# Attention loop of a text and image embedding kernel: TensorE's work put in order of its matmuls' tile shape, and VectorE's steps reordered with it

### What does this kernel compute?

```python
def _L0_attn_ref(x, w_qkv, b_qkv, w_proj, ...):          # 8 heads of 8
    qkv = (x @ w_qkv.T + b_qkv).reshape(b, n, 3, h, hd).transpose(2, 0, 3, 1, 4)
    q, k, v = (qkv[0], qkv[1], qkv[2])
    qgr, _ = jnp.linalg.qr(q)
    kgr, _ = jnp.linalg.qr(k)
    attn_grass = jnp.einsum('bhnd,bhmd->bhnm', qgr, kgr) ** 2 * grassman_scale
    dots = jnp.einsum('bhnd,bhmd->bhnm', q, k)
    attn_eucl = dots * scale
    attn_riem = dots ** 2 * riem_scale
    a = jnp.concatenate([attn_eucl, attn_riem, attn_grass], axis=1)   # 24 channels
    ...                                                               # batch norm: scale and shift
    a = jnp.einsum('oc,bcnm->bonm', conv_w, a) + conv_b[None, :, None, None]
    a = jax.nn.softmax(a, axis=-1)
    out = jnp.einsum('bhnm,bhmd->bhnd', a, v)
    return out.transpose(0, 2, 1, 3).reshape(b, n, c) @ w_proj.T + b_proj
...
h = h + _L0_attn_ref(_layernorm(h, axis=-1), ...)
h = h + _L0_ffn_ref(_layernorm(h, axis=-1), ...)
```

### Which lines change?

TensorE's slot is put in another order, so that matmuls of one tile shape follow each other. With the tile of each group in brackets:

- before: dots0 [64*128], values' product [128*64], dots1 [64*128], sums [128*64], queries and keys [128*128], dots2 [64*128], t1 [128*128], linear0 [64*128], mixed0 [64*64], dots3 [64*128], mixed1 [64*64], t2, v and p [128*128], dots4 [64*128], projection [128*128], linear1 [64*128], mixed2 [64*64], q2 [128*64], dots5 [64*128], mixed3 [64*64], turned values and t4a [128*128], linear2 [64*128], mixed4 and mixed5 [64*64], turned values and router [128*128];
- after: dots0, queries and keys, linear0, dots1 [64*128], values' product [128*64], t1 [128*128], sums [128*64], dots2 [64*128], mixed0 [64*64], t2, v and p [128*128], dots3, linear1, dots4 [64*128], mixed1 and q2 [64*64], dots5, linear2 [64*128], turned values, t4a and projection [128*128], mixed2 [64*64], turned values and router [128*128]. A mixed group is now what were two.

The queries and keys are computed with tiles of 64 rows, one per sample of the pair; their input comes through a new tile `x_a`, filled by a DMA from `hn_t` for each pair. q2 also has 64 rows. The maxima are spread over the 8 keys of a head by a `tensor_reduce` with maximum over one element, where a `tensor_copy` stood. VectorE's order was: reciprocal and output, maxima and spread, scores0, subtraction, residual and moments, normalised rows, scores1 and fold, copies of the turned rows, scores2 and the rest of the fold, router. It becomes: normalised rows, maxima and spread, scores0, subtraction, reciprocal and output, scores1 and fold, copies of the turned rows, residual and moments, scores2 and the rest of the fold, router. The t4a transposes go to bank 7 instead of bank 4. ScalarE's copies and squares follow TensorE's order.

```diff
+        x_a = [two([N]) for _ in range(2)]
...
+            if b1:
+                dve.wait_ge(ev("t1_done"), s)
...
+                dve.wait_ge(ev("mn_done"), s)
+                for c in range(2):
+                    nc.vector.tensor_reduce(mnx[:, :, c], mn.unsqueeze(3).unsqueeze(4).to_broadcast([P, 2, H, 8, 1]), AX.X,
+                                            ALU.max)
+                    ins = nc.vector.tensor_reduce(
+                        mnx5[:, c], mn5.unsqueeze(2).unsqueeze(3).to_broadcast([2 * TOK, H, 8, 1]), AX.X, ALU.max)
+                ins.then_inc(ev("mn_ready"), 1)
+            scores(0)
+            if b1:
+                dve.wait_ge(ev("t2_done"), s)
+                for b in range(2):
+                    nc.vector.tensor_tensor(ll[p1][:, b], ll[p1][:, b],
+                                            bank[7][:, b * N:b * N + N].unsqueeze(1).to_broadcast([P, TILES, N]),
+                                            ALU.subtract).then_inc(ev("sub_done"), 1)
...
-            if b1:
-                dve.wait_ge(ev("t1_done"), s)
...
-                                        AX.XY, ALU.max).then_inc(ev("mn_done"), 1)
-                dve.wait_ge(ev("mn_done"), s)
-                for c in range(2):
-                    nc.vector.tensor_copy(mnx[:, :, c], mn.unsqueeze(3).to_broadcast([P, 2, H, 8]))
-                    ins = nc.vector.tensor_copy(mnx5[:, c], mn5.unsqueeze(2).to_broadcast([2 * TOK, H, 8]))
-                ins.then_inc(ev("mn_ready"), 1)
-            scores(0)
...
-                dve.wait_ge(ev("t2_done"), s)
+            scores(1)
+            if a:
...
+            def stage(t, par):
+                if isinstance(t, int):
+                    sp.wait_ge(ev("hn_t_ready"), PAIRS)
+                need(sp, ev("qk_pair_mm"), t - 1)
+                sp.dma_start(x_a[par].unsqueeze(1), hn_t[:, bass.ds(t, 1), :]).then_inc(ev(f"x_loaded{par}"), 16)
+            slots(sp, 0, 2, PAIRS, PAIRS, 2, stage)
...
-                act.wait_ge(ev("q_mm"), t + 1)
+                act.wait_ge(ev("qk_pair_mm"), t + 1)
...
-                nc.scalar.activation(qq[par].rearrange("p a b -> p (a b)"), bank[6][:, 0:2 * N], ACT.Identity,
-                                     bias=b_qkv[:, 0:1]).then_inc(ev("q_copied"), 1)
+                nc.scalar.activation(qq[par], psum[:, 5:7, 0:N], ACT.Identity, bias=b_qkv[:, 0:1]).then_inc(ev("q_copied"), 1)
...
                 later = prep and not (isinstance(t1, int) and t1 == 0)
                 if a:
                     squares(0)
-                    squares(1)
                 if later:
                     copy_q(t1, p1)
                 if a:
-                    squares(2)
+                    squares(1)
                 if later:
                     copy_k(t1, p1)
                 if a:
-                    squares(3)
+                    squares(2)
                 if prep:
...
                 if a:
-                    squares(4)
+                    squares(3)
                 if b1:
                     exponents(0)
+                if a:
+                    squares(4)
...
-            def queries_keys(s, t1):
-
+            def queries_keys(s, t1, p1):
+
+                pe.wait_ge(ev(f"x_loaded{p1}"), 8 * (t1 - p1) + 16)
                 need(pe, ev("q2_ready"), t1)
                 need(pe, ev("vt_copied"), NVT * s)
-                for o, w, done in ((bank[6], wq_dup, "q_mm"), (bank[5], wk_dup, "k_mm")):
+                for i, w in enumerate((wq_dup, wk_dup)):
                     for b in range(2):
-                        ins = mm(o[:, b * N:b * N + N], w[:, b, :],
-                                 hn_t[:, bass.ds(t1, 1), :].rearrange("p a b -> p (a b)"), start=True, stop=True)
-                    ins.then_inc(ev(done), 1)
+                        half = slice(b * D, b * D + D)
+                        ins = mm(bank[5 + b][:, i * N:i * N + N], w[half, b, :],
+                                 x_a[p1][half, :], start=True, stop=True)
+                ins.then_inc(ev("qk_pair_mm"), 1)
...
-                def mixed(i):
-
-                    j, k = divmod(i, 2)
-                    if k == 0:
-                        pe.wait_ge(ev("sq_done"), STEPS * s + i + 2)
-                        need(pe, ev("scores_out"), RUNS * s + j)
-                        if j == 0:
-                            pe.wait_ge(ev("lin_ready"), s + 1)
-                        for x in range(RUN):
-                            lo = (RUN * j + x) * P
+                def linear(j):
+
+                    need(pe, ev("scores_out"), RUNS * s + j)
+                    if j == 0:
+                        pe.wait_ge(ev("lin_ready"), s + 1)
+                    for x in range(RUN):
+                        lo = (RUN * j + x) * P
+                        for b in range(2):
+                            half = slice(b * D, b * D + D)
+                            mm(bank[2 + b][:, x * N:x * N + N],
+                               linb[u][half].rearrange("p s o k -> p (s o k)")[:, lo:lo + P],
+                               qq[u][half, b, :], start=x == 0, stop=False)
+
+                def mixed(j):
+
+
+                    for k in range(2):
+                        for c in range(2):
+                            half, other = slice(c * D, c * D + D), slice(D - c * D, P - c * D)
                             for b in range(2):
-                                half = slice(b * D, b * D + D)
-                                mm(bank[2 + b][:, x * N:x * N + N],
-                                   linb[u][half].rearrange("p s o k -> p (s o k)")[:, lo:lo + P],
-                                   qq[u][half, b, :], start=x == 0, stop=False)
-                    for c in range(2):
-                        half, other = slice(c * D, c * D + D), slice(D - c * D, P - c * D)
-                        for b in range(2):
-                            x = (b + k) % 2
-                            ins = mm(bank[2 + b][other if b else half, 0:W], mix[half, x, :], sq[b][(u + j) % 2][half, x, :],
-                                     start=False, stop=k == 1)
-                    if k:
-                        ins.then_inc(ev("lg_done"), 1)
+                                x = (b + k) % 2
+                                ins = mm(bank[2 + b][other if b else half, 0:W], mix[half, x, :],
+                                         sq[b][(u + j) % 2][half, x, :], start=False, stop=k == 1)
+                    ins.then_inc(ev("lg_done"), 1)
 
                 def turn_values(r):
...
                         pe.wait_ge(ev("vbt_ready"), s + 1)
-                    if r == 1 and prep:
-                        pe.wait_ge(ev("q2_ready"), t1 + 1)
+                        if prep:
+                            pe.wait_ge(ev("q2_ready"), t1 + 1)
+                    if r == 1:
+                        pe.wait_ge(ev("sq_done"), STEPS * s + STEPS)
...
                 if a:
                     dots(0)
+                if prep and not (isinstance(s, int) and s == -1):
+                    queries_keys(s, t1, p1)
+                if a:
+                    linear(0)
+                    dots(1)
                 if b2:
                     pe.wait_ge(ev("exp_done"), 2 * (s - 1))
                     pe.wait_ge(ev("vt_copied"), NVT * (s - 1))
-                    need(pe, ev("hs2_ready"), s - 3)
+                    need(pe, ev("h_added"), s - 2)
...
-                if a:
-                    dots(1)
-                if b2:
-                    pe.wait_ge(ev("es_ready"), s - 1)
-                    for b in range(2):
-                        ins = mm(bank[4][b * D:b * D + D, N:2 * N], sum_ones[:, :], es[:, b, :], start=True, stop=True)
-                    ins.then_inc(ev("av_done"), 1)
-                if prep and not (isinstance(s, int) and s == -1):
-                    queries_keys(s, t1)
-                if a:
-                    dots(2)
...
+                if b2:
+                    pe.wait_ge(ev("es_ready"), s - 1)
+                    for b in range(2):
+                        ins = mm(bank[4][b * D:b * D + D, N:2 * N], sum_ones[:, :], es[:, b, :], start=True, stop=True)
+                    ins.then_inc(ev("av_done"), 1)
                 if a:
+                    dots(2)
                     mixed(0)
-                    dots(3)
-                    mixed(1)
                 if b1:
                     pe.wait_ge(ev("mn_ready"), s)
                     for b in range(2):
...
-                    pe.wait_ge(ev("q_copied"), t1 + 1)
+                    pe.wait_ge(ev("kp_copied"), t1 + 1)
...
-                    pe.wait_ge(ev("kp_copied"), t1 + 1)
...
                 if a:
+                    dots(3)
+                    linear(1)
+                if prep:
+                    pe.wait_ge(ev("p_copied"), t1 + 1)
+                    pe.wait_ge(ev("v_copied"), t1 + 1)
+                if a:
                     dots(4)
+                    mixed(1)
+                if prep:
+                    for b in range(2):
```

(128 more changed lines are left out.)

27 lines of the change are left out of this document (3 added, 24 removed).

### Where does the old version spend its time?

How to read it: one execution, slowest core, us unless ns; L and a number is a source line. 1 busy time by engine, 2 the same in 40 slices (tenths; PEclk the granted TensorE clock), 3 DMA queues, 4 the chain that set the end, 5 groups by cost and what they waited for, 6 DMA issues and landing times.

```text
span 1493.0 us, 40181 instructions
## 1 busy us (share of the span) xinstructions
PE 1331.5 (89%) x14839; PEld 967.2 (65%) x14839; DVE 1016.0 (68%) x2495; ACT 702.1 (47%) x1533; POOL 683.1 (46%) x607
## 2 busy tenths in 40 slices
PE   4999849990699999999999999999826999999998
PEld 2767525550466767676776676767525888888887
DVE  4553278868367877787777777877765666666665
ACT  2443212220255555555555555555313666666665
POOL 1222576014277878787878787878420000000000
PEclk9755769995699999999999999999957999999999
DMA  8200011000000000000000000000002333333332
GB/s 108 46 4 4 18 25 20 1 1 0 0 2 2 2 1 0 0 0 0 0 0 0 0 0 0 0 0 0 1 0 98 95 123 95 104 115 96 123 94 66
DMA packets 47105, 46.46 MB, mean 31 GB/s; under 512 B 40112, under 2 KB 41904, under 8 KB 42960
## 3 DMA queue, kind: packets, MB, share of 16 engines
q1 hardware_dynamic: 45008, 43.71, 11.0%
q0 software_dynamic: 2048, 2.10, 0.7%
HBM read 42.81 MB, written 2.98 MB: 31 GB/s over the span
## 4 chain that ended last, share of the span: by engine, by line
PE 77%; DVE 17%; issue 3%; ACT 1%; DMA 1%; POOL 0%; SPq 0%; DVEq 0%; ACTq 0%; POOLq 0%
PE bank L1655 11%; PE bank L1673 10%; PE bank L1500 10%; PE bank L1524 9%; PE bank L1517 5%; PE bank L1550 5%; DVE arena L462 3%; PE bank L1339 3%; PE bank L1460 2%; PE bank L1440 2%; DVE arena L492 2%; PE bank L1326 2%; PE bank L1306 1%; PE bank L1431 1%; PE bank L1366 1%
## 5 line engine op out<-in xcount | busy, mean ns | idle before, releaser
L1091 ACT ACTIVATE arena<-bank,b_col 128x266 f32<-128x266 f32 x576 | 232.6, 483 | 144.5 <-PE bank L1655 144.4
L606 DVE TENSOR_TENSOR arena<-arena 128x532 f32<-128x532 f32 x256 | 179.2, 710 | 121.0 <-ACT arena L1091 109.1
L1027 ACT ACTIVATE arena<-bank 128x798 f32<-128x798 f32 x192 | 160.5, 836 | 179.2 <-PE bank L1500 179.1
L462 DVE TENSOR_SCALAR arena<-bank,score_c 128x798 f32<-128x798 f32 (+2 forms) x128 | 104.7, 839 | 126.7 <-PE bank L1524 125.5
L1500 PE MATMUL bank<-arena 64*128 64x133 f32 x2304 | 184.2, 293 | 3.0 <-ACT arena L1027 2.4
L1655 PE MATMUL bank<-arena,w_both 64*128 64x133 f32 x2304 | 175.4, 290 | 0.9 <-DVE arena L594 0.9
L1500 PEld LDWEIGHTS bank<-arena 64*128 64x128 f32 x2304 | 146.4, 188 | 43.2 <-issue 32.6
L899 POOL COPY arena<-hn_t 128x133 f32 (+1 forms) x32 | 9.5, 300 | 355.2 <-PE bank L1655 349.1
L837 POOL TENSOR_TENSOR arena<-arena,head_of 128x2304 f32<-128x2304 f32 x32 | 133.0, 4155 | 73.1 <-ACT arena L1006 73.1
L1524 PE MATMUL bank<-arena,mix 64*64 64x399 f32 x1536 | 165.6, 516 | 0.0
L1673 PE MATMUL bank<-arena,w_s 128*64 128x133 f32 x2304 | 165.4, 283 | 0.0
(11 more groups left out here) (327 smaller groups left out, 2455.0 us busy)
## 6 DMA issues: line engine op xcount, KB each, us to landing
arena<-gate_table SPq DMA_DIRECT2D x32, 1064.0 KB
out_dram<-arena SPq DMA_DIRECT2D x64, 32.0 KB
arena<-in_x_dram SPq DMA_DIRECT2D x1, 1344.0 KB, 16.1
arena<-in_x_dram SPq DMA_DIRECT2D x1, 1328.0 KB, 18.6
w_both<-in_L_ffn_W1p_dram SPq DMA_DIRECT2D x2, 512.0 KB
h_txt<-root_table,arena POOLq DMA_INDIRECT x64, 2.4
out_dram<-arena SPq DMA_DIRECT2D x64, 1.2 KB
w_s<-in_L_ffn_W2p_dram SPq DMA_DIRECT2D x2, 256.0 KB
```

The source lines that it names most:

```text
L462: ins = nc.vector.tensor_scalar(ll[u][:, :, RUN * j + lo:RUN * j + lo + n, :].rearrange("p b t n -> p b (t n)"), psum[:, 2:4, lo * N:(lo + ...
L606: nc.vector.tensor_tensor(h, h, gates[par][:, e].unsqueeze(1).to_broadcast([P, 2, 2, N]), ALU.mult).then_inc(ev("weighted"), 1)
L1027: nc.scalar.activation(sq[i % 2][(u + i // 2) % 2], psum[:, 0:2, 0:W], ACT.Square).then_inc(ev("sq_done"), 1)
L1091: nc.scalar.activation(hg[e][:, c].rearrange("p (b n) -> p b n", b=2), psum[:, 2 * (e % 3):2 * (e % 3) + 2, c * N:c * N + N], ACT.Gelu, bi ...
```

### How fast was the old version?

| what | value |
|---|---|
| time, median of 3 runs | 1507.88 us (1496.81 to 1510.19) |
| the profiled execution: time, span | 1494.77 us, 1493.0 us |
| busy over the span | PE 1331.5 us (89%), DVE 1016.0 (68%), ACT 702.1 (47%), POOL 683.1 (46%) |
| granted TensorE clock, mean | 0.911 |
| steady attention, 700 to 900 us | PE 198.99 of 200 us, clock 1.00, POOL 160.68, DVE 155.46, ACT 108.93 |

### What was expected?

TensorE set the pace at 21.46 us per slot; after the change VectorE's loop was to bound it at about 19.6. Over 32 slots that saves 60 us, from 1507.88 to about 1448 us, range 1412 to 1482.

### What happened to the run time?

Change in run time: +9.1%.

The changed kernel takes 1638.56 us (median of 4 runs, 1630.62 to 1653.44) against 1503.12 us (1496.81 to 1510.19): a ratio of 1.091, 95% interval 1.081 to 1.101. It is 9% slower, where 1448 us was forecast.

What follows compares the result with a forecast made beforehand.

Steps and rivals of the forecast that it cites:

- VectorE's loop: Steady attention: VectorE's 16.7 us of work, 2.1 of waits and some 0.8 of hand-overs make 19.6 us per slot.
- GpSimd's 17.2 us of work still fit: Steady attention: GpSimd's work per slot, 17.2 us, was held to fit still in the shorter slot of about 19.6 us.
- The adverse case: TensorE and VectorE wait for each other, some 3.5 us per slot: slot 22.3 us, whole 1535; slower by over 1%: 0.05.
- A reduce changes little: Spread of the maxima on VectorE: a reduce in place of the copies, 0.22 us each, was held to change little.
- TensorE's saving: TensorE alone falls to about 18.8 us per slot; the slot goes from 21.46 to about 19.6, 32 slots saving 60 us.
- Queries and keys: TensorE's queries and keys, in halves beside each other, take about 0.45 us instead of 1.10, saving 0.6 per slot.
- A removed change of tile shape: TensorE's slot: each change costs about 0.16 us; about 11 fewer were to save 1.8 us.
- VectorE's place in the loop: Linear2 waits for scores1, then VectorE waits about 2 us for linear2, turned values and t4a.

### Why was the prediction wrong, and where it was right?

**The main cause.** The change is 9.1% slower because VectorE's block of normalised rows, moved to the head of its row, runs into GpSimd's multiplications for the keys and the linear terms, 4.15 and 2.16 us, and each f32 `tensor_scalar` from SBUF to SBUF that stands under one of them lasts until it ends. Two instructions of 64 elements, 0.3 us each without a collision, took 6.43 us together. The maxima over the keys stand behind them, and TensorE waited 4.72 us in the slot shown for those, in front of their second transposes (t2). With the kernel before, TensorE's order untouched, moving this block alone under the two multiplications made it 8.3% slower (one run, 1618 against 1495 us). And one added wait in the changed kernel, which starts GpSimd's two instructions only after the block and leaves every order as it is, took the kernel from 1.091 to 0.978 times the kernel before.

**The loss per slot.** A slot of the changed kernel takes 27.25 us, with the added wait 20.44. Of the 6.8 us between them 4.7 are the gap. The stretch from t2 to the next mixed group took 832.01 - 825.79 = 6.22 us after the gap, and 807.66 - 803.56 = 4.10 us without one: 2.1 us more, with the clock at 0.50 to 0.55 instead of 1.00.

**The step that failed.** The forecast took VectorE's loop as its 16.7 us of work plus 2.1 us of waits and 0.8 us of hand-overs, with the durations of the profile before. That is the step that failed: in the new place the block of normalised rows, 1.7 us in the profile before, took 6.9 us. The durations held only where the instructions then stood, at times when GpSimd ran short instructions or none. The forecast checked that GpSimd's 17.2 us of work still fit, but not which VectorE instruction would now stand under which GpSimd instruction. The profile before had the warning: there a maximum of two tiles of 10 elements took 2.13 us and ended at 822.25 us, with GpSimd's instruction of 819.97 to 822.23 us. VectorE's timeline and GpSimd's of the kernel before:

```profile
820.12 2.13 DVE L554 TENSOR_TENSOR arena<-arena 128x10 f32<-128x10 f32 x1
```

```profile
819.97 2.26 POOL L886 TENSOR_TENSOR arena<-arena,head_of 128x1152 f32<-128x1152 f32 x1
```

Here the operation has two SBUF inputs. The Trainium skill, SBUF — State Buffer, section "SBUF: two separate sides", names both kinds, a two-port mode and two SBUF inputs, and the trace agrees, with these 2.13 us for the second kind.

**The adverse case** of the forecast was waits of TensorE and VectorE for each other, about 3.5 us per slot and 1535 us in all, at 5%. It had the direction, but no third engine, and left out the clock. The slot it gave was 22.3 us; measured were 27.25, that is about 8.5 above the 18.8 that it put TensorE alone at, and 5.8 above the kernel before.

**"A reduce changes little".** The forecast held the spread of the maxima by a `tensor_reduce` to be worth little, because the copies took 0.22 us each. That is wrong once the block is out of the way. With the block moved behind the output step, the reduce took 0.28 us and the kernel 1489 us; with the old copies put back the 128x128 copies took 1.58 us in the mean, and the kernel 1604 us. The spread then stands under GpSimd's long multiplication, and only the reduce passes it. In the changed kernel itself the spread starts at 825.02 us, after GpSimd's two instructions have ended (823.96), and no run shows that the form of the spread matters there.

**TensorE's saving.** The direction was right, the size was not. With the collision taken away a slot fell from 21.46 to 20.44 us, where 19.6 had been forecast, and the kernel by 39 us, from 1494.1 to 1454.7, where 60 had been forecast. That 1454.7 lies near the forecast 1448 is partly luck: the forecast counted from 1507.88 us. TensorE was busy 193.38 of 200 us in this run at a clock of 1.00, so about 19.8 us of a slot, not 18.8. Its waits for the router copy (0.41 us) and for ScalarE (0.26 us) are most of the rest, and none is for the scores: in this run it is TensorE that sets the pace, and not, as forecast, the loop through VectorE. Queries and keys took 816.47 - 816.01 = 0.46 us (0.45 forecast). A removed change of tile shape was sized too high, at 0.16 us: a linear group takes 0.88 us alone, as in the kernel before, and 817.21 - 816.47 = 0.74 us in a row of its own shape; a dots group 0.88 and 0.78. That is 0.10 to 0.14 us each. The two orders, group by group, differ by 10 changes and not by about 11, so these are worth 1.0 to 1.4 us, not 1.8. What makes up the rest of the 1.0 us that TensorE's work came out longer was not tested. The Trainium skill, TensorEngine Tiling (Array Packing), section "Key Properties", says that a change of tiling mode drains TensorE; the trace shows no drain as such, but a cost that fits, these 0.10 to 0.14 us.

**VectorE's place in the loop.** The forecast had TensorE's last linear group wait for the second scores (scores1) of VectorE, and VectorE wait for TensorE behind it. With the block put between the first and second scores, away from the long GpSimd instructions, just this was seen: it lengthened that stretch by its own 1.6 us, TensorE waited 1.2 to 1.6 us for scores1, and the kernel took 1489 us, 0.997 times the kernel before. That is nearly the whole saving gone, though the block met only a GpSimd instruction of 0.94 us. With the block at the head of the row and the added wait, TensorE didn't wait for scores1. Where in the row a block stands thus counts twice: for whom it holds up, and for what runs beside it.

### What carries over to other kernels?

Before moving a VectorE instruction, lay GpSimd's timeline beside its new place: an f32 `tensor_scalar` or `tensor_copy` within SBUF, or a `tensor_tensor` of two SBUF inputs, can last until the GpSimd instruction that it meets has ended, however small it is itself (here 4.3 us for 64 elements, 2.13 us for 10). Put such instructions where GpSimd is idle or short, let GpSimd wait for them if it has time to spare, or use a form that does not wait (here a reduce over one element in place of a copy); cutting GpSimd's instructions into pieces helped only in part here (1547 us against 1639, and 1495 for the kernel before). Where a third engine makes the one that bounds the kernel pause, count the slow clock after the pause as well.

### What did the runs show of the hardware?

- A VectorE instruction that starts by the profile just before a GpSimd instruction may still wait for it: in the changed kernel the first `tensor_scalar` of the block, at 817.57 us, lasted until 821.9 under a GpSimd instruction of 817.68 us; with the block moved in the kernel before, the second, at 820.37 us, took 4.23 us under one of 820.39 us.
- The wait goes the other way too. In the changed kernel a VectorE `tensor_tensor` of two SBUF inputs started at 813.35 us and kept its 0.99 us; GpSimd's multiplication for the values, stamped 813.79, took 2.58 us. In a slot of the run with the block behind the output step, where GpSimd's began first, it took 2.17.
- With GpSimd's work in pieces of 1.17 us, consecutive VectorE instructions each waited for one piece (2.46 and 2.34 us for two each): the two engines took turns.
- A pause of TensorE of 4.72 us, in a stretch otherwise busy at clock 1.00, was followed by 6.2 us at 0.50 to 0.55. The pause came in slot after slot: in 700 to 900 us there were 7, together 31.3 us.
